# Four sums over graph edges and an attention sum: GpSimd copies its own row indices, and the attention weights, in place of ScalarE

## The edit

GpSimd copies the indices of four tiles (128 x 4 int32) itself before the first of each four indirect DMAs, and waits for its own copy before it issues them. In the attention sum GpSimd also copies the nine numbers of each edge tile (128 x 9) behind that tile's row place before its indirect DMA, one copy for each tile, without waiting for it; ScalarE waits for `given` before it weighs the tile. ScalarE's `stage` and `give` are gone. No transfer, matmul or addition changes. In the attention sum the semaphore increment `granted` on GpSimd goes too.

```diff
--- before.py
+++ after.py
@@ -1154,7 +1154,7 @@
         hot, hot_first = s.sb("hot", [P, 2 * HOTS, P]), s.sb("hot_first", [P, 2 * HOTS, P])
         part = [s.ps(f"part{i}", [P, 2 * F]) for i in range(RING)]
         gathered = [s.sem(f"gathered{n}") for n in range(BT)]
-        granted, indexed, freed = s.sem("granted"), s.sem("indexed"), s.sem("freed")
+        given, indexed, freed = s.sem("given"), s.sem("indexed"), s.sem("freed")
         hot_ready, first_ready = s.sem("hot_ready"), s.sem("first_ready")
         weighed, summed, added = (s.sem(n) for n in ("weighed", "summed", "added"))
         held = s.sem("held")
@@ -1178,11 +1178,15 @@
             @block.gpsimd
             def _(pool):
                 def half(g, h, more):
-                    pool.wait_ge(indexed, g + (h + 1))
                     for n in range(BT):
 
                         pool.wait_ge(freed, g * BT + (h * BT + n + 1))
-                        pool.sem_inc(granted, 1)
+                        if n % 4 == 0:
+
+                            pool.tensor_copy(index[:, h, n:n + 4], col(other, g * BT + (h * BT + n), 4)).then_inc(indexed, 1)
+                            pool.wait_ge(indexed, g * (BT // 4) + (h * (BT // 4) + n // 4 + 1))
+                        pool.tensor_copy(rows[:, n, F:F + ATT], att[:, bass.ds(g * BT + (h * BT + n + 1), 1), 0:ATT].rearrange(
+                            "p o c -> p (o c)")).then_inc(given, 1)
                         pool.indirect_dma_start(
                             rows[:, n, 0:F], None, h_table,
                             bass.IndirectOffsetOnAxis(index[:, h, n:n + 1], 0)).then_inc(gathered[n], 16)
@@ -1192,27 +1196,16 @@
             @block.scalar
             def _(act):
                 least = [act.alloc_register(f"{s.name}_done{n}") for n in range(BT)]
-
-                def stage(g, h):
-                    act.copy(index[:, h % 2, :], col(other, g * BT + h * BT, BT)).then_inc(indexed, 1)
-
-                def give(g, h, n):
-                    act.copy(rows[:, n:n + LAG, F:F + ATT], att[:, bass.ds(g * BT + (h * BT + n + 1), LAG), 0:ATT])
 
                 def half(g, h, more):
                     done = at_least_one(act, least, registers(nc, mybir.EngineType.Activation, pairs, T_DONE,
                                                               g * BT + h * BT, 1, TILES + 2 * BT))
                     for n in range(BT):
-                        if n == 2 and more:
-
-                            stage(g, h + 1)
                         act.wait_ge(gathered[n], g * 16 + (h + 1) * 16)
 
                         act.wait_ge(summed, done[n])
                         act.sem_inc(freed, 1)
-                        if n % LAG == LAG - 1 and (more or n + 1 < BT):
-
-                            give(g, h + (n + 1) // BT, (n + 1) % BT)
+                        act.wait_ge(given, g * BT + (h * BT + n + 1))
                         for hd in range(1, HEADS):
                             head = rows[:, n, hd * C:(hd + 1) * C]
                             last = act.activation(head, head, ACT.Copy,
@@ -1221,8 +1214,6 @@
 
 
                 act.sem_inc(freed, BT - LAG)
-                give(0, 0, 0)
-                stage(0, 0)
                 halves(act, half)
 
             @block.tensor
```

## The computation

```python
def _edge_gat(x, ...):                       # layer 0: attention sum, 4 heads x 128
    h = (x @ W).reshape(n, H, C)
    ...
    ex = jnp.exp(alpha - amax[dst])
    msg = h[src] * att[:, :, None]
    out = jax.ops.segment_sum(msg, dst, num_segments=n).reshape(n, H * C) + bias

def _gcn_conv(x, W, b, src, dst, w, n_nodes):    # layer 1, twice
    out = jax.ops.segment_sum(h[src] * norm[:, None], dst, num_segments=n_nodes)

msg = x[row] * edge_weight[:, None]              # layer 2
x_neigh = jax.ops.segment_sum(msg, col, num_segments=n_nodes)

messages = support[src] * edge_vals[:, None]     # layer 3
output = jax.ops.segment_sum(messages, dst, num_segments=input.shape[0])
```

## Where the time went without the edit

| what | before |
| --- | --- |
| time, median of 3 runs | 4140.93 us (4137.46 to 4141.31) |
| profiled execution: its own time | 4137.55 us |
| profiled execution: its span | 4135.7 us |
| GpSimd (POOL) busy | 2937.7 us, 71% |
| TensorE (PE) busy | 2943.6 us, 71% |
| VectorE (DVE) busy | 2563.6 us, 62% |
| ScalarE (ACT) busy | 1778.9 us, 43% |
| mean DMA rate | 126 GB/s |

### Profiler output for the unedited kernel

One profiled execution on the slowest core, in us unless ns is written; L12 is line 12 of the kernel. 1 busy time (PEld: TensorE's weight loads), 2 busy tenths in 40 slices (PEclk: granted clock), 3 DMA queues, 4 the chain that ended last, 5 costly groups with the idle time before them and its releaser, 6 DMA issues. The chain is left out here.

```text
span 4135.7 us, 63790 instructions
## 1 busy us (share of the span) xinstructions
PE 2943.6 (71%) x11605; PEld 1590.5 (38%) x11606; DVE 2563.6 (62%) x4871; ACT 1778.9 (43%) x3948; POOL 2937.7 (71%) x3207
## 2 busy tenths in 40 slices
PE   7567776267788767766646766876778899588773
PEld 6344444145555344444324444332222344222221
DVE  9655555567888674444544444666667744566667
ACT  1111111267777663444333444325555533355554
POOL 7777777667777567777677777666777767577772
PEclk8776777599999885567766677899999999799997
DMA  3212110176676153333343333326667701467674
GB/s 112 82 50 68 52 58 26 32 231 196 199 202 198 50 153 100 102 102 102 96 152 101 102 102 101 78 65 184 200 200 203 203 26 42 131 202 202 199 201 132
DMA packets 207412, 520.84 MB, mean 126 GB/s; under 512 B 63334, under 2 KB 70638, under 8 KB 206892
## 3 DMA queue, kind: packets, MB, share of 16 engines
q0 software_dynamic: 157600, 413.73, 35.3%
q1 hardware_dynamic: 49714, 105.90, 8.0%
HBM read 475.94 MB, written 43.49 MB: 126 GB/s over the span
## 5 line engine op out<-in xcount | busy, mean ns | idle before, releaser
L1580 PE MATMUL g_part<-g_rows,g_hot 128*128 x3328 | 1522.3, 597 | 607.5 <-ACT g_rows L1511 337.4
L1558 DVE TENSOR_TENSOR k_acc<-k_acc,g_part 128x256 f32 (+1 forms) x1664 | 921.6, 554 | 749.2 <-PE g_part L1580 615.8
L1580 PEld LDWEIGHTS g_part<-g_rows,g_hot 128*128 128x128 f32 x3328 | 716.1, 236 | 1413.6 <-issue 1349.6
L1511 ACT ACTIVATE g_rows<-g_rows,k_rec 128x256 f32<-128x256 f32 (+1 forms) x1176 | 680.7, 579 | 850.0 <-DMA g_rows<-hidden_scaled,g_index 275.2
L639 POOL DMA_INDIRECT edges_by_dst<-fr_records,f_dst_slots x392 | 383.8, 979 | 167.6 <-issue 166.0
L1186 POOL DMA_INDIRECT at_rows<-h_table,at_index x392 | 388.8, 992 | 144.0 <-ACTq L1212 77.6
L1527 POOL DMA_INDIRECT g_rows<-support,g_index x392 | 383.8, 979 | 149.5 <-ACTq L1510 84.1
L1527 POOL DMA_INDIRECT g_rows<-x,g_index x392 | 383.3, 978 | 137.1 <-ACTq L1510 85.2
L1527 POOL DMA_INDIRECT g_rows<-hidden_scaled,g_index x392 | 383.2, 978 | 132.0 <-issue 111.9
L1527 POOL DMA_INDIRECT g_rows<-x_scaled_w,g_index x392 | 381.4, 973 | 131.2 <-issue 114.0
L1248 PE MATMUL at_part<-at_rows,at_hot 128*128 x832 | 363.2, 518 | 117.9 <-ACT at_rows L1218 67.4
(11 more groups left out here) (410 smaller groups left out, 3642.0 us busy)
## 6 DMA issues: line engine op xcount, KB each, us to landing
f_rows<-low_rows SPq DMA_DIRECT2D x28, 896.0 KB
x<-n_out SPq DMA_DIRECT2D x50, 256.0 KB, 4.2
f_x_in<-in_x SPq DMA_DIRECT2D x25, 256.0 KB, 2.8
h_table<-f_h SPq DMA_DIRECT2D x25, 256.0 KB, 2.0
gat_h_all<-h_table SPq DMA_DIRECT2D x5, 1280.0 KB, 17.5
n_x<-in_x SPq DMA_DIRECT2D x25, 256.0 KB, 3.8
n_x<-x SPq DMA_DIRECT2D x25, 256.0 KB, 3.4
support<-k_acc SPq DMA_DIRECT2D x25, 256.0 KB, 2.7
```

The lines of the kernel that those rows point to most:

```text
L1511: act.activation(rows[:, n, :], rows[:, n, :], ACT.Copy, scale=col(rec[:, :, R_W], g * BT + (h * BT + n))).then_inc(weighed, 1)
L1558: dve.tensor_tensor(here, here, part[u % RING][:, 0:width].unsqueeze(1), ALU.add).then_inc(added, 1)
L1580: pe.matmul(part[u % RING][:, 0:width], hot[:, u % (2 * HOTS), :], rows[:, bass.ds(place[n], 1), :].rearrange("p o f -> p (o f)"), start=T ...
```

## Timing with the edit

Run time went up by 9.6%.

The changed kernel took 4540.2 us, the median of 8 runs (4533.68 to 4542.64), against 4141.12 us for the kernel before in the same session (8 runs, 4136.72 to 4141.91). The ratio is 1.0964, with a 95% interval of 1.0952 to 1.0976: slower by 399 us.

The account below looks back on a forecast made before the run. The prediction took GpSimd's chain of indirect DMAs to bound all five sums. From 4141 us it added 335 for waited index copies and 80 for attention copies, less 20 back: 4536, predicted as 4540 us, range 4460 to 4620.

Parts of the forecast that it names:

- GpSimd bounds all five sums, also at 512 wide: All five sums: 392 indirect DMAs each on GpSimd set the pace; 512 wide, one every 1.26 us with a 0.30 us gap.
- 515 to 520 us each: Sums outside attention: GpSimd's indirect DMAs with the idle time before them were put at 515 to 520 us a sum.
- A waited copy costs 0.68 us: Index copies on GpSimd, 98 in each sum: one copy with its wait adds about 0.68 us, 335 us for five sums.
- A copy nobody waits for costs 0.2 us: Attention sum: 392 unwaited copies on GpSimd cost between 0.13 and 0.68 us each, taken as 0.2, or 80 us.
- ScalarE gives 20 us back: Work taken from ScalarE: some 20 us come back, mostly in the attention sum, where ScalarE was late at times.
- The terms of the attention sum add: Attention sum: 67 us of waited copies and 80 us of unwaited ones, less some 20 us back, were simply summed.
- The other side: GpSimd's copies fit inside the 0.30 us gaps and waits for ScalarE vanish: about 4115 us; faster had chance 0.03.

## Looking back

### Why the prediction was right, and which terms were off

The change made the kernel slower, from 4141 to 4540 us, and the prediction was 4540 us with a range of 4460 to 4620. The mechanism held, but that the number was met to the microsecond is luck: the four plain sums lost 26 us more than forecast, the attention sum 22 us less, and the two misses cancel.

The main cause of the measured outcome: GpSimd issues the indirect DMAs that set the pace of all five sums, and 490 times it now waits for an index copy that it has just issued. Each such wait puts 0.81 us between the copy's end and the next DMA, so that two DMAs are 1.02 us apart where they were 0.30. Making the same copies one group of four ahead, with the waits still in place, brought the loss from 399 down to 103 us. Halving the number of index copies and waits, with the same indices, brought it to 216 us in one run. With the index copies alone moved to GpSimd the loss was 364 us.

- *GpSimd bounds all five sums, also at 512 wide.* Right. GpSimd's busy and idle time in the five sums grew by 399.0 us and the span by 399.5 us, so the loss lies in its work and pauses there. In the 512-wide sums DMAs followed every 1.26 us before, with the gap at the same 0.30 us floor as in the narrow sums, although many gaps were charged to ScalarE. Where the gap is no longer than the floor, such a charge hides no lost time. The two 512-wide sums lost about 138 us together and the two 256-wide ones 156 (one row holds the index copies of three sums; a third of it is put to each), so slack absorbed some 10 us in a wide sum at most. The prediction read the four plain sums as 515 to 520 us each; they took 512.6 to 533.3, a misreading that its sum does not rest on.
- *A waited copy costs 0.68 us, read from a scatter where two copies and a wait stand between two DMAs: 1.11 us from the first copy's start to the DMA, less 0.13 for the second copy and 0.30 for the plain gap.* The mechanism was right, the size a little low. In the timeline it is 1.02 - 0.30 = 0.72 us, and over the four plain sums 294.0 us / 392 copies = 0.75 us, with stretched copies and DMAs and a few longer waits in it. The prediction had 268 us for these four sums, and they lost 294. What was off is taking the second copy out in full at 0.13 us: 1.11 - 0.13 was 0.98 us, and the loop has 1.02.
- *A copy nobody waits for costs 0.2 us, an estimate between 0.13 and 0.68; 392 of them 80 us, and ScalarE gives 20 us back: 60 net.* With the weights copies alone on GpSimd the attention sum lost 64 us and the kernel 55. The net term of 60 holds, but its parts do not, so this too is in part luck. A typical copy adds only 0.06 us to the gap, 24 us for 392. Copies that stretch when they begin during a one-hot operation of VectorE add 33 us, and the DMAs' own time grew by 12 us. These come to 69 us, so relieving ScalarE gave back about 5 us and not 20, an estimate from these rows.
- *The terms of the attention sum add: 67 + 80 - 20 = 127 us.* This step failed: the sum lost 105 us. With the index copies alone moved it lost 72, with the weights copies alone 64, and together the two lost 31 us less than that adds up to. One weights copy in four runs inside the pause that the index copy's wait has opened (0.82 us with it, 0.79 without), and fewer of the others stretched: 50 weights copies took over 0.25 us in the changed kernel, 111 with the weights copies alone.
- *The other side: the copies run inside the gaps of 0.30 us and the time falls to 4115 us.* Partly true of copies that are not waited for right away: with a copy of 0.20 us in it the gap is 0.36 us, so most of the copy fits. Yet with the index copies ahead the kernel was still 2.5% slower than before, since every copy adds something to the engine that sets the pace, and taking work from ScalarE gave back next to nothing. In the changed kernel its idle time before the attention multiplications rose from 100.7 to 254.1 us.
- TensorE's mean granted clock fell from 0.832 to 0.815 and its busy time rose by 72 us. Neither carries the loss: TensorE waited longer for ScalarE's rows, and ScalarE for the gathers, as the idle times and what ended them show (busy us, mean ns | idle before). The first two groups are of the kernel before, the last two of the changed kernel.

```profile
L1580 PE MATMUL g_part<-g_rows,g_hot 128*128 x3328 | 1522.3, 597 | 607.5 <-ACT g_rows L1511 337.4
...
L1218 ACT ACTIVATE at_rows<-at_rows,gat_att 128x128 f32<-128x128 f32 x1176 | 384.0, 392 | 100.7 <-DMA at_rows<-h_table,at_index 65.4
```

```profile
L1567 PE MATMUL g_part<-g_rows,g_hot 128*128 x3328 | 1594.9, 620 | 825.8 <-ACT g_rows L1496 466.5
...
L1211 ACT ACTIVATE at_rows<-at_rows,gat_att 128x128 f32<-128x128 f32 x1176 | 386.7, 392 | 254.1 <-DMA at_rows<-h_table,at_index 213.3
```

What stays open is what the 0.81 us consist of. Where another copy follows the wait, that copy starts 0.16 us after the index copy's end, and the DMA begins 0.66 us after that start. So the signal itself takes at most 0.16 us, and the rest lies between the met wait and the start of the indirect DMA. With the wait met in advance that part does not show. That the engine's queue then prepares the DMA while the one before still runs is an inference from these gaps; no run took it apart.

### What to carry to other kernels

Before moving a small operation to an engine, read the gap between its back-to-back instructions: GpSimd's indirect DMAs stood 0.30 us apart whatever the profile charged the gap to, so it had no slack, while ScalarE was busy for 43% of the span. If the engine that sets the pace must prepare its own operands, issue the preparation a few instructions ahead and wait for it late: the same 490 copies with the same 490 waits cost about 300 us less that way. Price such a step from a place in the trace that has the same sequence (operation, wait, operation), not from the operation's own 0.2 us.

### What the runs showed of the hardware that was not expected

GpSimd's instructions stretch when they begin while VectorE runs an operation with both inputs in SBUF. With only the weights copies moved, 129 of the attention sum's 392 weights copies began during a one-hot operation of VectorE (both inputs in SBUF) and took 0.46 us on average, and the other 263 took 0.20. All 111 copies that were more than 0.05 us above the median began during such an operation and ended 0.04 to 0.06 us after it; the other 18 began in its last 0.2 us. The 203 that began during VectorE's addition, which has one input in PSUM, took 0.20 us too. Of the indirect DMAs in the same sum 61 began during a one-hot operation and took 1.32 us on average, the others 0.97; in the kernel before it was 92 with 1.13 us against 0.95. By these figures the copies' stretching is 129 x 0.26 = 33 us of the 64 us that the attention sum lost in that run.

The Trainium skill, SBUF — State Buffer, section "SBUF: two separate sides", says that GpSimd shares a pair of ports with VectorE, and that a VectorE operation "with two SBUF inputs (only against a GpSimd op that reads SBUF)" takes it for its whole length. The trace agrees, with the copy that waited out 0.70 us beside a VectorE operation of 0.69 us, and with the addition out of PSUM, during which none of that run's copies that began stretched.
